# Cross-attention keys: one head group copied within SBUF, the rest in rounds of three and four

### What is the reference?

```python
# L0: attention of x over the context, then three experts, a router and a gate
evidence = softmax(layernorm(x) @ Wq @ (ctx @ Wk).T / sqrt(128)) @ (ctx @ Wv)
combined = concat([layernorm(x), evidence, cond])
routed   = sum_e softmax(combined @ router_W + router_b)[e] * (silu(combined @ w1[e] + b1[e]) @ w2[e] + b2[e])
x1       = x + sigmoid(gate(combined)) * (routed @ out_w + out_b)
# L1: 16 heads of 8, queries from x1 (56 rows), keys and values from ctx (1500 rows)
xq, xkv  = ada_layernorm(x1, cond), ada_layernorm(ctx, cond)
q, k, v  = xq @ Wq + bq, *(xkv @ Wkv + bkv)
out      = softmax(q @ k.T / sqrt(8)) @ v          # per head
y        = x1 + out @ Wp + bp
```

### Which lines change?

- Batch 0's key rounds are windows 0, 1-3 and 4-7 instead of 0-1, 2-4 and 5-7. All six slots of window 0 are copied straight from `kpc` within SBUF (five by SyncE, one by ScalarE's queue); windows 1-7 go through DRAM.
- Parts 1 and 2 of batch 0, and all parts of batch 1, are stored in one DMA each instead of two; batch 1's part 0 is stored after all of batch 0's fetches, no longer between its rounds.
- On TensorE, `keys(0, 1)` moves behind the routed product and its projection by `out_w`, `keys(0, 2)` behind the centering of x1, `centered_weights(1)` ahead of both; `keys(1, 1)` and `keys(1, 2)` move behind the third and fourth of the first six maxima, two value projections behind all six. ScalarE and VectorE follow that order.
- VectorE writes the first and third `qblk` block, ScalarE the second and fourth, with a wait for each; two warming matmuls ahead of the first maximum go.
- The context's first loads: the last 13 rows are loaded per chunk, no longer for all chunks at once.

```diff
...
 SP_ = S + FULL - KP + 1
 Q_PART = [0, 1, 2, 0, 1, 0]
 K_PART = [0, 0, 0, 1, 1, 2]
-K_WINDOWS = ((0, 2), (2, 5), (5, 8)), ((0, 4), (4, 8))
+K_WINDOWS = ((0, 1), (1, 4), (4, 8)), ((0, 4), (4, 8))
 SLOT_STEP = len(Q_PART)
 SLOTS = 16 * SLOT_STEP
 MROWS = slice(SLOTS, SLOTS + 2)
...
         def load_context(queue, b, c):
             tiles = slice(TPC * c, TPC * c + TPC)
-            queue.dma_start(ctxn[b][0:CTX_SPLIT, tiles, :], context(b)[0:CTX_SPLIT, tiles]).then_inc(sem(f"loaded_ctx{b}_{c}"), 16)
-
-        def load_last(queue, b):
-            queue.dma_start(ctxn[b][CTX_SPLIT:KP, :, :], context(b)[CTX_SPLIT:KP]).then_inc(sem(f"loaded_last{b}"), 16)
+            for rows_of in (slice(0, CTX_SPLIT), slice(CTX_SPLIT, KP)):
+                queue.dma_start(ctxn[b][rows_of, tiles, :], context(b)[rows_of, tiles]).then_inc(sem(f"loaded_ctx{b}_{c}"), 16)
         block = ctx.enter_context(nc.Block())
...
             load("A", pa[:, :], a["A"])
             for b in range(B):
                 load_context(sp, b, 0)
-                load_last(sp, b)
             load("B", pb[:, :], a["B"])
             for c in range(1, NC):
                 for b in range(B):
...
                 part = K_PART[slots[0]]
                 lo, hi = windows
-                sp.wait_ge(sem(f"k_stored{b}_{part}"), 32)
+                sp.wait_ge(sem(f"k_stored{b}_{part}"), 16 if b or part else 32)
                 for slot in slots:
                     sp.dma_start(kst[b][slot:SLOTS:SLOT_STEP, lo:hi, 0:S], k_scr[b][part].rearrange("(w r) s -> r w s", r=16)[:, lo:hi, :]
                                  ).then_inc(sem(f"k_loaded{b}_{lo}"), 16)
-            def store_part(b, part):
-                store(b, part, 0, NC - 1)
-                store(b, part, NC - 1, NC)
-
             def fetch_part(b, windows, part):
                 fetch(b, windows, [n for n in range(len(K_PART)) if K_PART[n] == part])
-            first = K_WINDOWS[0][0]
-            store_part(0, 0)
-            store(0, 1, 0, 2)
-            store(0, 1, 2, 3)
-            store(0, 2, 0, 2)
-            fetch_part(0, first, 0)
-            store(0, 2, 2, 3)
-            fetch_part(0, first, 1)
+            def copy(part, w):
+
+                sp.wait_ge(sem(f"kpart0_{part}"), NC)
+                for slot in [n for n in range(len(K_PART)) if K_PART[n] == part]:
+                    sp.dma_start(kst[0][slot:SLOTS:SLOT_STEP, w, 0:S], kpc[0][16 * w:16 * w + 16, part, :]).then_inc(sem(f"k_loaded0_{w}"), 16)
+
+            store(0, 0, 0, NC - 1)
+            store(0, 0, NC - 1, NC)
+            copy(0, 0)
+            copy(1, 0)
+            store(0, 1, 0, NC)
+            store(0, 2, 0, NC)
             for windows in K_WINDOWS[0][1:]:
                 for part in range(3):
                     fetch_part(0, windows, part)
-                if windows[0] == K_WINDOWS[0][1][0]:
-                    store_part(1, 0)
-            store_part(1, 1)
-            store_part(1, 2)
+            for part in range(3):
+                store(1, part, 0, NC)
             for windows in K_WINDOWS[1]:
                 for part in range(3):
                     fetch_part(1, windows, part)
...
                 fill(u, last)
-            keys(0, 1)
             pe.wait_ge(sem("loaded_E"), 16)
             pe.wait_ge(sem("hs_ready"), 1)
             pe.wait_ge(*been_read("hT0_2"))
...
             for k in range(2 * E):
                 last = mm(bank[3][:, 0:Q], pe_[:, k * H:(k + 1) * H], hw[:, k, :], start=False, stop=(k == 2 * E - 1))
             last.then_inc(sem("routed_full"), 1)
-            keys(0, 2)
+            centered_weights(1)
             pe.wait_ge(sem("routed_ready"), 1)
             mm(bank[3][:, 128:128 + Q], pe_[:, E_AT["ow"]], routed[:, :], start=True, stop=True).then_inc(sem("o2_ready"), 1)
-            centered_weights(1)
-            transposes("hT", 1, 0, hn[1])
+            keys(0, 1)
             pe.wait_ge(sem("x1_ready"), 1)
             mm(bank[2][:, 0:Q], center, x1T[:, :], start=True, stop=True).then_inc(sem("xc_ready"), 1)
-            transposes("hT", 1, 1, hn[1])
+            keys(0, 2)
             layer_norm_var(1)
             pe.wait_ge(sem("xs_ready"), B)
             mm(bank[7][:, 0:Q], Wq1, xs[:, :], start=True, stop=True).then_inc(sem("qraw_full"), 1)
+            transposes("hT", 1, 0, hn[1])
+            transposes("hT", 1, 1, hn[1])
             value_projection(0, 0)
             layer_norm_spread(1)
             value_projection(0, 1)
...
                     pe.wait_ge(sem("pads_clear"), B + 1)
                     for c_before in range(2):
                         pe.wait_ge(*been_read(f"v0_{c_before}"))
-                if c == 0 and w % HW == 0:
-                    pe.wait_ge(sem(f"qblk_ready{w // HW}"), 2)
+                if c == 0 and b == 0 and w in (0, HW):
+                    pe.wait_ge(sem("qblk_of_dve"), 1 + w // HW)
+                if c == 0 and b == 0 and w in (1, HW + 1):
+                    pe.wait_ge(sem("qblk_of_act"), 1 + w // HW)
                 if c == 0 and w in [lo for lo, hi in K_WINDOWS[b]]:
-                    if n == 0:
-                        keep_warm(2, maxima_bank(n))
-                    pe.wait_ge(sem(f"k_loaded{b}_{w}"), 16 * len(K_PART) + (0 if b or w else 16))
+                    pe.wait_ge(sem(f"k_loaded{b}_{w}"), 16 * len(K_PART))
                 mm(bank[maxima_bank(n)][:, 0:CH], qblk[0:SLOTS, b, w, :], kst[b][0:SLOTS, w, c * CH:(c + 1) * CH],
                    start=True, stop=True).then_inc(sem("a_full"), 1)
...
                 if n >= 2:
                     pe.wait_ge(sem("exp_done"), n - 1)
                 elif n == 0:
-                    pe.wait_ge(sem("qblk_ready1"), 2)
+                    for by in ("act", "dve"):
+                        pe.wait_ge(sem(f"qblk_of_{by}"), 2)
                     pe.wait_ge(sem("ones_loaded"), 16 * B)
                 for t, w, j in products:
                     last = mm(scB[n % 2][:, j * W2:(j + 1) * W2], kst[b][0:ROWS, w, t * KP:t * KP + FULL], qblk[0:ROWS, b, w, 0:W2],
...
                 pe.wait_ge(*free("yc"))
                 fill("yc", mm(turn_bank("yc")[:, 0:B], pg[:, G_AT["Wp"]], vc[:, :], start=True, stop=True))
-            keys(1, 1)
-            keys(1, 2)
             for k in range(FIRST):
                 maxima(k)
-                if k == 2:
-                    value_projection(0, 2)
-                if k == 4:
-                    value_projection(1, 0)
+                if k in (2, 3):
+                    keys(1, k - 1)
+            value_projection(0, 2)
+            value_projection(1, 0)
             spread_maxima(0)
             stages = {"v1_": lambda c: value_projection(1, c), "yc": lambda _: shift_projection(),
                       "m": spread_maxima, "sum": sums, "y": project}
...
             copy_transposes("hT", 0, 2, hT)
             act.wait_ge(sem("lwt_full"), 1)
             run(lwT[:, :], lwt, ACT.Copy, scale=2.0).then_inc(sem("lwT_ready"), 1)
-            first_part(0, 1)
             act.wait_ge(sem("gate_ready"), 1)
             act.wait_ge(sem("hgb_ready"), 1)
             run(gth, bank[4][:, 0:Q], ACT.Tanh, scale=0.25, bias=hgb[:, 0:1]).then_inc(sem("gth_ready"), 1)
             second_part(0, 0)
             act.wait_ge(sem("routed_full"), 1)
             run(routed[:, :], bank[3][:, 0:Q], ACT.Copy, scale=0.25).then_inc(sem("routed_ready"), 1)
-            first_part(0, 2)
-            second_part(0, 1)
             copy_weights(1)
+            first_part(0, 1)
             act.wait_ge(sem("xc_ready"), 2)
             run(sq[1][:, :], bank[2][:, 0:Q], ACT.Square).then_inc(sem("sq_ready"), 1)
             act.wait_ge(sem("scq_ready"), 1)
             for b in range(B):
                 at = slice(b * T, b * T + T)
                 run(xs[:, at], bank[2][:, at], ACT.Copy, scale=scq[:, b:b + 1]).then_inc(sem("xs_ready"), 1)
-            second_part(0, 2)
-            copy_transposes("hT", 1, 0, hT)
+            first_part(0, 2)
+            second_part(0, 1)
             act.wait_ge(sem("qraw_full"), 1)
             run(qraw[:, :], bank[7][:, 0:Q], ACT.Copy, scale=float(DH) ** -0.5).then_inc(sem("qraw_ready"), 1)
+            copy_transposes("hT", 1, 0, hT)
+            second_part(0, 2)
             def copy_values(b, c):
                 u = f"v{b}_{c}"
...
             copy_transposes("hT", 1, 1, hT)
             copy_values(0, 0)
             act.wait_ge(sem("kpart0_2"), NC)
-            for w in range(*K_WINDOWS[0][0]):
-                slot = K_PART.index(2)
-                act.dma_start(kst[0][slot:SLOTS:SLOT_STEP, w, 0:S], kpc[0][16 * w:16 * w + 16, 2, :]).then_inc(sem("k_loaded0_0"), 16)
+            slot = K_PART.index(2)
+            act.dma_start(kst[0][slot:SLOTS:SLOT_STEP, 0, 0:S], kpc[0][0:16, 2, :]).then_inc(sem("k_loaded0_0"), 16)
+            copy_values(0, 1)
             copy_transposes("hT", 1, 2, hT)
             first_part(1, 0)
             whole(1, 0)
             for half in range(2):
```

(33 more changed lines are left out.)

### What did one profiled run look like?

The page is one execution under the profiler, slowest core; times in us unless marked ns, Lnnn a source line. Parts: engine busy times, 40 slices in busy tenths (PEclk is TensorE's granted clock), DMA queues, the critical chain, the costliest instruction groups (busy, mean ns, idle before and its releaser), DMA issues.

```text
span 102.4 us, 2628 instructions; the slowest of 8 cores (100.3 to 102.4 us)
## 1 busy us (share of the span) xinstructions
PE 91.1 (89%) x1010; PEld 63.4 (62%) x1010; DVE 66.0 (64%) x202; ACT 61.5 (60%) x131; POOL 20.6 (20%) x29
## 2 busy tenths in 40 slices
PE   5999989999999997998679599899999999899931
PEld 2467538987987786645439276466656667577520
DVE  1157989893487446654969849908999999305040
ACT  7903335678356597499843439466447774996710
POOL 7400000029009534045980000300000000000000
PEclk9999999999999999999995799999999999999998
DMA  2999999400000216779998995985000000000000
GB/s 56 229 197 279 283 335 314 170 13 0 0 6 0 100 66 238 131 160 243 261 135 293 162 213 138 232 221 128 6 0 0 6 0 0 17 1 0 6 0 11
DMA packets 6095, 11.91 MB, mean 116 GB/s; under 512 B 1237, under 2 KB 3029, under 8 KB 6084
## 3 DMA queue, kind: packets, MB, share of 16 engines
q1 hardware_dynamic: 6020, 11.65, 45.5%
q10 hardware_dynamic: 64, 0.10, 0.3%
HBM read 9.29 MB, written 2.36 MB: 114 GB/s over the span
## 4 chain that ended last, share of the span: by engine, by line
PE 56%; DVE 21%; DMA 7%; ACT 6%; issue 4%; SPq 4%; DVEq 0%; ACTq 0%
DVE mx L1201 11%; PE bank L736 8%; DMA kst<-k_scr 7%; PE bank L714 6%; PE bank L466 5%; PE bank L679 4%; PE bank L557 3%; SPq L332 3%; PE bank L459 3%; PE bank L541 3%; PE bank L492 2%; PE bank L756 2%; PE bank L613 2%; PE bank L591 2%; PE bank L534 2%
## 5 line engine op out<-in xcount | busy, mean ns | idle before, releaser
L1201 DVE TENSOR_REDUCE mx<-bank 112x1 f32<-112x500 f32 x48 | 29.5, 670 | 8.2 <-PE bank L679 8.1
L679 PE MATMUL bank<-kst,qblk 96*128 96x500 bf16 x48 | 16.9, 390 | 1.7 <-DMA kst<-k_scr 1.5
L714 PE MATMUL bank<-qblk,kst 98*128 98x112 bf16 x192 | 17.2, 216 | 0.2
L714 PEld LDWEIGHTS bank<-qblk,kst 98*128 98x128 bf16 x192 | 13.1, 100 | 6.7 <-issue 0.9
L959 ACT ACTIVATE pd<-bank 125x448 f32<-125x448 f32 x20 | 10.5, 543 | 8.4 <-PE bank L714 8.1
L959 ACT ACTIVATE P0T<-bank 125x448 f32<-125x448 f32 x15 | 7.8, 543 | 3.7 <-PE bank L714 3.6
L466 PE MATMUL bank<-warm 128*128 128x512 bf16 x19 | 7.2, 498 | 1.5 <-DVE warm L1033 1.2
L1220 DVE RECIPROCAL rsB<-bank 128x112 f32<-128x112 f32 x4 | 3.4, 852 | 7.7 <-PE bank L747 7.7
L679 PEld LDWEIGHTS bank<-kst,qblk 96*128 96x128 bf16 x48 | 4.4, 104 | 5.7 <-DVE mx L1201 2.9
L736 PE MATMUL bank<-pd,v 125*32 125x112 f32 x160 | 7.6, 265 | 0.0
L389 POOL TENSOR_TENSOR kpc<-ctxT,kpc 128x500 bf16<-128x500 f32 x6 | 6.7, 1133 | 2.9 <-ACT kpc L879 2.9
(11 more groups left out here) (205 smaller groups left out, 180.1 us busy)
## 6 DMA issues: line engine op xcount, KB each, us to landing
kst<-k_scr SPq DMA_DIRECT2D x12, 187.5 KB, 4.7
kst<-k_scr SPq DMA_DIRECT2D x12, 140.6 KB, 4.4
k_scr<-kpc SPq DMA_DIRECT2D x6, 250.0 KB, 5.1
ctxn<-ctx SPq DMA_DIRECT2D x6, 224.0 KB, 5.7
k_scr<-kpc SPq DMA_DIRECT2D x6, 125.0 KB, 5.0
pd<-D SPq DMA_DIRECT2D x1, 513.5 KB, 11.4
pe<-E SPq DMA_DIRECT2D x1, 512.0 KB, 12.0
kst<-k_scr SPq DMA_DIRECT2D x5, 93.8 KB, 3.7
```

Source lines behind the costliest of these rows:

```text
L679: mm(bank[maxima_bank(n)][:, 0:CH], qblk[0:SLOTS, b, w, :], kst[b][0:SLOTS, w, c * CH:(c + 1) * CH], start=True, stop=True).then_inc(sem(" ...
L714: last = mm(scB[n % 2][:, j * W2:(j + 1) * W2], kst[b][0:ROWS, w, t * KP:t * KP + FULL], qblk[0:ROWS, b, w, 0:W2], start=True, stop=True)
L1201: v.tensor_reduce(mx[:, n // NC, n % NC:n % NC + 1], bank[maxima_bank(n)][0:W2, 0:CH], AX.X, ALU.max).then_inc(sem("a_free"), 1)
```

### What were the times without the change?

| | us |
|---|---|
| median of 3 runs (lowest, highest) | 103.94 (103.92, 104.66) |
| the profiled execution's own time | 104.22 |
| its span on the slowest core (all cores 100.3 to 102.4) | 102.4 |
| PE busy, share of the span | 91.1, 89% |
| DVE busy | 66.0, 64% |
| ACT busy | 61.5, 60% |
| POOL busy | 20.6, 20% |

### What was predicted before the run?

It took DMA of the keys to bound the kernel from 38 to 59 us, then TensorE and VectorE together; 103.9 + 2.3 (later seventh maximum) - 1.0 (removed wait) = 105.2, predicted 105.0 us, 8 in 10 between 102.4 and 106.8.

### What happened to the run time?

Run time went up by 5.0%.

| | before | after |
|---|---|---|
| median of 4 runs (lowest, highest), us | 103.93 (103.57, 104.66) | 109.49 (108.74, 110.77) |
| ratio, 95% interval | | 1.050 (1.041 to 1.059) |
| the profiled execution's own time, us | 104.22 | 109.6 |
| its span on the slowest core (all cores), us | 102.4 (100.3 to 102.4) | 107.8 (105.7 to 107.8) |
| PE, DVE, ACT busy, us | 91.1, 66.0, 61.5 | 91.7, 65.7, 62.1 |

What follows compares the result with a forecast made beforehand.

Steps and rivals of the forecast that it cites:

- With one key product fewer ahead of x1, and window 0 copied within SBUF, the first maximum comes earlier: Ahead of the first maximum: window 0 needs only SBUF copies, last part lands near 45, start about 2 us earlier.
- The keys are ready and the store is issued near 42: Batch 0's round for windows 1-3: last key part complete near 40.7 us, its store to DRAM issued near 42.
- its store ... takes 5.1 to land: Window 1's way through DRAM: store lands after 5.1 us, fetch issued near 47.3 takes 4.4, window 1 comes near 51.3.
- 3.5 to 4 us: Behind window 1's arrival: three reductions, two value projections and setting the maxima; seventh maximum near 54.8 instead of 52.47, 2.3 later.
- The wait at 59.02: TensorE's 1.23 us DMA wait should go, batch 1's store no longer preceding batch 0's last fetches; gives back 0.7 to 1.2.
- the later key products: Ahead of window 0's copies: last key part ready on GpSimd some 0.9 us after the 39.93 of before.
- The strongest way to the other side: Stores and fetches land in 3.5 us each, window 1 near 48.8, seventh maximum keeps its place: 102.8 us.

### Why was the prediction wrong?

The forecast was "slower", 105.0 us with a range of 102.4 to 106.8; the kernel took 109.49. The direction and the mechanism, a wait for window 1, were right; two terms of the sum were far too small. The seventh maximum was forecast for 54.8 us and came at 59.4 (median of the 8 cores), 4.6 us later: 1.8 of that is window 1's arrival (forecast 51.3, measured 53.1), 2.8 the stretch from there to the seventh maximum (forecast 3.5, measured 6.3). The time is off by about as much.

**The main cause.** Each window takes three maxima. With key rounds of windows 0, 1-3 and 4-7, window 1 is wanted after only three of them, at 46.4 us (44.6 plus 1.85), but it comes through DRAM with the second round, and the fourth maximum is reduced at 53.7 (medians of 8 cores). VectorE, which must reduce 48 maxima at 0.60 us each, and TensorE stand still for some 7 us, and then work at half clock. The fourth maximum is 4.8 us later than before, the stretch to the seventh 2.6 us longer, and 1.1 us is given back: 6.3 us on the median core's span. With window 1 also copied within SBUF, TensorE had it 2.7 us earlier and the median core was 2.2 us faster, so the late window carries at least that much of the loss; the time itself rose to 1.060 of before, as batch 1's keys then came late on one core.

**With one key product fewer ahead of x1, and window 0 copied within SBUF, the first maximum comes earlier: right.** "About 2 us" was forecast; the first maximum started 2.5 us earlier (44.6 instead of 47.1, medians). It was worth nothing, since only three maxima could use it.

**The keys are ready and the store is issued near 42: right.** The last store was issued at 41.9 us. Two slips stand in the working: a store issued at 42 that takes 5.1 and a fetch that takes 4.4 end at 51.5, not at 51.3; and of the eight fetches issued from 42.35 on in the kernel before, the first two belonged to windows 0-1, so those of windows 2-4 began at 43.57.

**The failed step: "its store ... takes 5.1 to land".** It took 8.4 us on the slowest core and 7.0 to 8.4 on all; the fetch behind it took 2.6 instead of 4.4 and gave part of that back. The median of the page before was taken over into a stretch with another load: in the changed kernel two whole stores (750 KB) and three fetches (422 KB) are issued within some 3 us, while before the same parts went out in six pieces from 33.8 to 41.7 us and landed after 1.8 to 4.8. The size alone doesn't decide it: a store of the same 375 KB, issued at 56.2 us in the changed kernel, landed after 3.7. With the stores in pieces and ahead of the SBUF copies they landed after 2.0 to 4.4 us on the 8 cores, the fourth maximum came 2.2 us sooner after the first store (1.2 us sooner by the clock, as the copies then wait), and the ratio fell from 1.050 to 1.037, with intervals that overlap a little. In the Trainium skill, "DMA: Bandwidth & Descriptors", section "Latency and other measured facts", the latency of HBM rises from 0.2 us on average to 2 us at high load. The trace agrees with the direction: stores to DRAM of the changed kernel landed after 2.1 to 2.5 us in the empty queue at 36.5 to 38 us and after 7.3 and 8.4 us in the full one. DRAM's latency can't be all of it: with window 1 copied within SBUF too, the first of these copies, issued right behind the same two stores, took 3.9 to 5.9 us, where a copy in the empty queue took 2.1. How the rest divides between latency and queueing isn't told apart here.

**The second failed step: from the fourth maximum to the seventh "3.5 to 4 us".** Counted from window 1's arrival, as the forecast did, it took 6.3 us, 7.0 on the slowest core; from the fourth maximum, 5.7. The forecast put three reductions, two value projections and the setting of the maxima into it and left out the key product behind the fourth maximum, 1.0 us at full clock. And the products ran at a granted clock of 0.50, the lower of the two levels (1.2 GHz), after TensorE had stood still for 7.55 us: 1.87 us for the key product's pair and 1.91 and 1.87 for the projections, where 1.0 and 1.05 were measured at full clock in the same trace. The prediction had named the clock but put no time on it. With 34 products whose results are not used in the wait the clock stayed at 1.00 and the stretch took 4.4 us, so 1.3 us of it was the clock. The kernel before has such a fall too, of 3.4 us on 6 of its 8 cores, but only behind the seventh maximum, from 52.5 us on. In the Trainium skill, "TensorE: Matmul & The Clock Gate", section "HAM oscillation — how this bites in real kernels", a wait for DMA between groups of matmuls is what throws the clock back, again and again; the trace of the changed kernel shows one such fall, behind its one long wait. Filling the wait with the real work instead moved the seventh maximum 2 us forward and gained nothing in the end: the clock fell all the same, in a wait of 3.4 to 4.8 us, and the units of scores behind it ran slowly.

**"The wait at 59.02", for windows 5-7, "gives back 0.7 to 1.2": the size came, in part by luck.** From the seventh maximum to the end it took 47.7 instead of 48.8 us (medians). But only two of the eight cores had had this wait (1.23 and 1.07 us). Five others had no wait for DMA there and still went from 48.8 to 49.2 us down to 47.7. On these five the clock's fall of 3.4 us had stood behind the seventh maximum before and stands ahead of it now; how much of their 1.1 us it explains wasn't tried alone.

**What was left out: the order on the engines.** The prediction priced the later key products at 0.9 us only. With the new order and the old transfers the first store went out 3.1 us later, windows 0-1 came 2.0 us later (49.1 us), and the seventh maximum 5.0 us later, as two key products then stood among the first six maxima; with the new transfers and the old order it was 5.1 us. The whole change has 7.4 us. Each of the two halves lengthens the same road (key product, parts, store, fetch, first maxima), so their costs overlap. The new cut of the context loads, to which the prediction gave nothing, wasn't tried alone; x1 was ready 1.0 us earlier than before (35.9 instead of 36.9, medians), so it held nothing up there. The end time of the order alone also holds a wait that the changed kernel doesn't have, batch 1's store standing in SyncE's program ahead of batch 0's last fetches.

**The strongest way to the other side**, stores and fetches of 3.5 us each and a time of 102.8, was tried in effect: with the stores in pieces, stores landing in 2.0 to 4.4 us and window 1's fetches in 2.6 to 4.2, the kernel was still 3.7% slower, as the fetches could start only behind the copies and the pieces, at 44 us and later, and window 1 was there at 51.8 and not at 48.8.

With window 1 copied too, batch 1's keys came late on the one core whose first store had gone out 1.8 us behind the median; on all cores the first of them landed 0.1 to 1.2 us ahead of their first use instead of 1.8 to 3.1. Not settled: why single cores start late, and what each of the two things, the form of the stores and their place ahead of the copies, brings by itself; they were changed together.

### What carries over to other kernels?

When the first piece of a staged transfer is made smaller to start sooner, ask when the second piece lands, and compare it with when the first is used up: three maxima are 1.85 us of work, and the next piece was 9 us away. A DMA's time to land went with the queue of that moment and not with the transfer's size alone (375 KB: 3.7 us at one time, 8.4 at another): take it from rows with the same load, not from a median over the page. And price a long TensorE idle time twice, once for the wait and once for the work at half clock behind it (1.3 us here).

### What did the runs show of the hardware?

- Stores of 125 and 250 KB to DRAM landed after 2.1 to 2.5 us when little else was queued, and a store of 375 KB after 8.4 us when 1.2 MB had been issued within some 3 us; another of 375 KB landed after 3.7. From 44 to 47 us the changed kernel's DMA engines were fully busy at only 129 GB/s on the slowest core (144 to 213 on the others); the kernel before had 265 GB/s at a share of 0.94 from 47 to 50.
- Copies of 46.9 KB from SBUF to SBUF landed in 2.1 to 2.2 us on SyncE's queue on the changed kernel's slowest core, from issue to landing, and the first of six behind two stores of 375 KB in 3.9 to 5.9 us. Five of them took SyncE 3.1 us to issue; the two stores behind them went out 1.9 and 1.3 us after their parts were complete (39.4 and 40.7 us).
- After an idle time of 7.55 us TensorE's granted clock was 0.50 for some 6 us more of work on the slowest core (53 to 59 us), and until 55.4 to 58.5 us on the others; 34 products of 128x512, results unused, kept it at 1.00 through the same wait.
